# A two-step graph layer with top-p attention: U1 and U2 taken from PSUM inside the first body, a shorter first trial, 32 values looked at, last masks in quarters

**Profile.** The page is one execution under the profiler, slowest core; times in us unless marked ns, Lnnn a source line. Parts: engine busy times, 40 slices in busy tenths (PEclk is TensorE's granted clock), DMA queues, the critical chain, the costliest instruction groups (busy, mean ns, idle before and its releaser), DMA issues.

```text
span 1436.1 us, 29717 instructions
## 1 busy us (share of the span) xinstructions
PE 1229.3 (86%) x9162; PEld 1037.9 (72%) x9162; DVE 1288.7 (90%) x7002; ACT 921.2 (64%) x1974; POOL 354.1 (25%) x584
## 2 busy tenths in 40 slices
PE   7899999999997989997999796919894965929896
PEld 3677777777785977887888786818784765828796
DVE  5799889988984898999989999899999998999995
ACT  4887888788757555755575655636664635636764
POOL 0221232123200341313141220202332312312242
PEclk9999999999998999998999898959997997969998
DMA  5000000000021440412132131211412031211311
GB/s 204 1 2 2 2 2 2 2 2 2 2 97 48 151 184 11 182 49 96 54 139 96 48 134 60 97 48 49 144 49 96 16 129 49 86 59 50 144 49 48
DMA packets 16599, 96.49 MB, mean 67 GB/s; under 512 B 1251, under 2 KB 8930, under 8 KB 9730
## 3 DMA queue, kind: packets, MB, share of 16 engines
q1 hardware_dynamic: 16384, 94.14, 18.6%
HBM read 92.43 MB, written 1.70 MB: 66 GB/s over the span
## 4 chain that ended last, share of the span: by engine, by line
PE 44%; DVE 37%; ACT 11%; issue 5%; POOL 1%; DVEq 1%; DMA 0%; SPq 0%; ACTq 0%; POOLq 0%
PE bank L616 25%; DVE cand L833 13%; PE bank L595 11%; DVE junkC L890 8%; PE bank L550 5%; ACT E L691 4%; DVE E L1232 2%; ACT blkT L716 2%; ACT cand L686 2%; DVE sub L1054 2%; DVE E L1234 1%; PE bank L631 1%; DVE junkS L890 1%; DVE slots L953 1%; ACT S L691 1%
## 5 line engine op out<-in xcount | busy, mean ns | idle before, releaser
L716 ACT ACTIVATE blkT<-bank 128x512 f32<-128x512 f32 (+1 forms) x728 | 406.7, 565 | 283.0 <-PE bank L595 279.0
L833 DVE MAX8 cand<-E 128x8 f32<-128x32 f32 (+1 forms) x2992 | 404.4, 192 | 37.2 <-ACT E L667 22.7
L616 PEld LDWEIGHTS bank<-X,blkT 128*128 128x128 f32 x2704 | 330.3, 192 | 107.8 <-ACT blkT L716 76.3
L616 PE MATMUL bank<-X,blkT 128*128 128x129 f32 (+1 forms) x2704 | 377.5, 282 | 13.9 <-ACT blkT L716 12.7
L595 PE MATMUL bank<-ident,S 128*128 128x128 f32 x1560 | 243.3, 276 | 16.0 <-POOL S L447 14.2
L595 PE MATMUL bank<-ident,E 128*128 128x128 f32 x1144 | 182.1, 284 | 81.9 <-DVE E L1234 81.9
L890 DVE SCALAR_TENSOR_TENSOR junkC<-cand,st 128x128 f32<-128x128 f32 (+2 forms) x390 | 241.1, 626 | 2.4
L616 PE MATMUL bank<-YF,blkT 128*128 128x128 f32 x1352 | 193.0, 287 | 43.1 <-ACT blkT L716 43.1
L616 PEld LDWEIGHTS bank<-YF,blkT 128*128 128x128 f32 x1352 | 172.5, 199 | 74.7 <-ACT blkT L716 63.6
L550 PE MATMUL bank<-kT,Q 64*128 64x512 f32 (+1 forms) x728 | 197.2, 614 | 7.9 <-ACT E L667 7.6
L595 PEld LDWEIGHTS bank<-ident,E 128*128 128x128 f32 x1144 | 142.8, 148 | 84.0 <-DVE E L1234 82.8
(11 more groups left out here) (222 smaller groups left out, 1336.2 us busy)
## 6 DMA issues: line engine op xcount, KB each, us to landing
S<-in_adj_dram SPq DMA_DIRECT2D x50, 1663.5 KB, 7.0
S<-in_adj_dram SPq DMA_DIRECT2D x2, 1455.6 KB, 8.1
X<-in_x_dram SPq DMA_DIRECT2D x6, 256.0 KB, 4.1
out_dram<-H SPq DMA_DIRECT2D x1, 1408.0 KB
S<-in_adj_dram SPq DMA_DIRECT2D x2, 194.9 KB, 9.9
u_in<-in_L_gnn_U_dram SPq DMA_DIRECT2D x4, 64.0 KB, 9.5
out_dram<-H SPq DMA_DIRECT2D x1, 128.0 KB
w_in<-in_L_gnn_W_dram SPq DMA_DIRECT2D x2, 32.0 KB, 2.0
```

The costliest lines, as they stand in the source:

```text
L616: m = pe.matmul(bank[int(u.acc)][:, 0:width], blkT[:, slot, b * P:(b + 1) * P], rhs[:, j, 0:width], start=(j == 0), stop=(j == NT - 1))
L716: act.activation(blkT[:, slot, 0:w], BLK[early][slot][:, 0:w], ACT.Copy).then_inc(blk_done, 1)
L833: v.max(cand[:, par, xx, 8 * r:8 * r + 8], E[where_e[self.s, self.p]][:, xx, r * w:min((r + 1) * w, N)]).then_inc(s_max, 1)
```

**Timings so far.**

| | before |
|---|---|
| median time | 1439.35 us (1435.52 to 1441.99, 3 runs) |
| profiled execution: time, span | 1437.9 us, 1436.1 us |
| mean granted TensorE clock | 0.934 |
| TensorE busy | 1229.3 us (86%) |
| VectorE busy | 1288.7 us (90%) |
| ScalarE busy | 921.2 us (64%) |
| GpSimd busy | 354.1 us (25%) |

**Task.**

```python
def _top_p_attention(X, W1, W2, W3):
    q = X @ W1.T @ W2.T
    k = X @ W3.T
    probs = jax.nn.softmax(q @ k.T / TAU, axis=-1)
    idx = jnp.argsort(-probs, axis=-1)
    sp = jnp.take_along_axis(probs, idx, axis=-1)
    cs = jnp.cumsum(sp, axis=-1)
    keep_sorted = cs - sp < TOP_P
    ...
    A = probs * mask
    return A / jnp.maximum(A.sum(-1, keepdims=True), 1e-12)
...
R = S + jnp.eye(N, dtype=X.dtype)
R = R / R.sum(-1, keepdims=True)
for n in range(STEPS):
    A = _top_p_attention(Xa, W1, W2, W3)
    Xf = R @ Xf
    Xa = A @ Xa
    Z = Z + Xf @ U1[n].T + Xa @ U2[n].T
h = X + Z
mu = h.mean(-1, keepdims=True)
var = jnp.mean((h - mu) ** 2, axis=-1, keepdims=True)
return (h - mu) / jnp.sqrt(var + LN_EPS) * ln_g + ln_b
...
x = _layernorm(x + _L0_gnn_ref(x, adj, ...), axis=-1)
```

**Change tried.** The constant of ranks of the first trial in the second step is 3 and not 5, and ScalarE takes the exponentials of the candidates in three pieces with three sums and not in two. The path `level` looks at 4 x 8 values and not 5 x 8. ScalarE copies the turned U1 and U2 at step 4 of the first body and not before it. For the last pair of the second step, the mask over a row is made in four quarters, and TensorE waits for the quarter that a chunk needs.

```diff
--- before.py
+++ after.py
@@ -39,7 +39,7 @@
     COARSE = [6, 6]
     FINE = [0, 3]
 
-    FIRST, RANKS = 3, 5
+    FIRST, RANKS, RANKS_0 = 3, 5, 3
     FACT = [[float(np.exp(g / 2 ** (k + 1))) for k in range(c + f)] for g, c, f in zip(LOG_RANGE, COARSE, FINE)]
     SLACK = 2e-6
     BIG = 1e30
@@ -48,7 +48,7 @@
     MW = NP // MATCH
     SLOTS = PARTS * 8
     SUB = 16
-    LOOKS = 5
+    LOOKS = 4
     AIM = 20.0
     K_FULL = 42
     QUARTERS = 4
@@ -61,6 +61,8 @@
 
 
     START_R, TURN_R = 2, 8
+
+    UT_AT = 4
     STEP_R = [4, 3] * 6 + [0]
 
     EARLY = (NT - 4) // CH, (NT - 2) // CH
@@ -248,6 +250,7 @@
         negm = sb("negm", [P, 2, 2])
         csum = sb("csum", [P, 2, 2])
         csum_low = sb("csum_low", [P, 2, 2])
+        csum_mid = sb("csum_mid", [P, 2, 2])
         Zh = sb("Zh", [P, 2, 2, 2])
         junkC = sb("junkC", [P, 2, max(NC)])
         slots = sb("slots", [P, 2, SLOTS])
@@ -324,6 +327,7 @@
         max_ready = sem("max_ready")
         e_ready = sem("e_ready")
         a_ready = sem("a_ready")
+        a_quarter = sem("a_quarter")
         diag_ready = sem("diag_ready")
         blk_ready = sem("blk_ready")
         blk_done = sem("blk_done")
@@ -583,10 +587,13 @@
             def turn(g, early):
                 u, c, slot = seq_unit[g], seq_chunk[g], seq_slot[g]
                 if c == 0:
-                    if u.kind == "A":
+                    if u.kind == "A" and not (u.s and u.pair == NPAIR - 1):
                         pe.wait_ge(a_ready, 2 * (u.s * NPAIR + u.pair) + u.x + 1)
-                    else:
+                    elif u.kind == "R":
                         pe.wait_ge(diag_ready, u.n + 1)
+                if u.kind == "A" and u.s and u.pair == NPAIR - 1:
+
+                    pe.wait_ge(a_quarter, MATCH * u.x + (c * BANK + CW[c] - 1) // MW + 1)
                 if seq_before[g] >= 0:
                     pe.wait_ge(blk_done, seq_before[g] + 1)
                 src = E[where_e[u.s, u.pair]][:, u.x, :] if u.kind == "A" else S[:, u.src, :]
@@ -675,12 +682,10 @@
                     store_logits(0, 0, c - 2)
             store_logits(0, 0, NCH - 2)
             store_logits(0, 0, NCH - 1)
-            act.wait_ge(u_turned, 1)
-            act.activation(UT[:, :, :], bank[7][:, :].rearrange("p (n d) -> p n d", n=2 * STEPS), ACT.Copy).then_inc(u_emptied, 1)
 
             def exp_candidates(gp, s, xx):
                 par = gp % 2
-                pieces = [(0, 8, csum)] if s == 0 else [(0, RANKS, csum), (RANKS, 8, csum_low)]
+                pieces = [(0, 8, csum)] if s == 0 else [(0, RANKS_0, csum), (RANKS_0, RANKS, csum_mid), (RANKS, 8, csum_low)]
                 for lo, hi, total in pieces:
                     c = cand[:, par, xx, 0:NC[s]].rearrange("p (n k) -> p n k", k=8)[:, :, lo:hi]
                     act.activation(c, c, ACT.Exp, bias=negm[:, par, xx:xx + 1], scale=1.0,
@@ -786,6 +791,9 @@
                         empty_out(u)
                     if 0 <= i - b.off < len(b.seqs):
                         empty_block(b.seqs[i - b.off], b.early)
+                    if b is bodies[0] and i == UT_AT:
+                        act.wait_ge(u_turned, 1)
+                        act.activation(UT[:, :, :], bank[7][:, :].rearrange("p (n d) -> p n d", n=2 * STEPS), ACT.Copy).then_inc(u_emptied, 1)
                     if i in b.emit:
                         store_logits(*b.emit[i])
                     m = i - b.off - b.look
@@ -920,11 +928,11 @@
                 def scratch(xx):
                     return junkC[:, xx, 0:n]
 
-                def leading(xx):
-                    return c(xx).rearrange("p (n k) -> p n k", k=8)[:, :, 0:RANKS]
-
-                def leading_scratch(xx):
-                    return junkC[:, xx, 0:n // 8 * RANKS].rearrange("p (n k) -> p n k", k=RANKS)
+                def leading(ranks):
+                    return lambda xx: c(xx).rearrange("p (n k) -> p n k", k=8)[:, :, 0:ranks]
+
+                def leading_scratch(ranks):
+                    return lambda xx: junkC[:, xx, 0:n // 8 * ranks].rearrange("p (n k) -> p n k", k=ranks)
 
                 link(v.tensor_tensor(two(Z), Zh[:, par, :, 0], Zh[:, par, :, 1], ALU.add))
                 z = two(Z)
@@ -934,7 +942,9 @@
                 link(v.tensor_scalar(two(THR), z, LEAST_SHARE[s] * fact[0] / NP, None, ALU.mult))
                 link.post(v.tensor_tensor(two(BUDGET), two(BUDGET), two(DROPZ), ALU.add))
                 if s:
-                    trials(link, leading, leading_scratch, fact[0:FIRST], fact[FIRST])
+                    trials(link, leading(RANKS_0), leading_scratch(RANKS_0), fact[0:1], fact[1])
+                    link.post(v.tensor_tensor(two(BUDGET), two(BUDGET), csum_mid[:, par, :], ALU.add))
+                    trials(link, leading(RANKS), leading_scratch(RANKS), fact[1:FIRST], fact[FIRST])
                     link.post(v.tensor_tensor(two(BUDGET), two(BUDGET), csum_low[:, par, :], ALU.add))
                 trials(link, c, scratch, fact[FIRST if s else 0:C], fact[C] if F else 1.0)
                 up = fact[C - 1] / (fact[C] if F else 1.0)
@@ -1226,10 +1236,27 @@
                             link(v.tensor_tensor(gone[:, :, :, :].rearrange(flat), gone[:, :, :, :].rearrange(flat),
                                                  wide(two(TSTAR), 8 * MATCH), ALU.mult))
                         for xx in range(2):
+                            def take_out(k):
+                                back = e[:, xx, k * MW:(k + 1) * MW][:, ::-1]
+                                link.post(v.match_replace(back, gone[:, xx, k, :], back, 0.0))
+
+                            def mask_quarter(k):
+                                piece = e[:, xx, k * MW:(k + 1) * MW]
+                                v.scalar_tensor_tensor(out=piece, in0=piece, scalar=one(TSTAR, xx), in1=piece, op0=ALU.is_ge,
+                                                       op1=ALU.mult, accum_out=part[:, xx, k:k + 1]).then_inc(a_quarter, 1)
+
+                            if s and p == NPAIR - 1:
+                                before = link.n
+                                take_out(0)
+                                for k in range(MATCH):
+                                    if k + 1 < MATCH:
+                                        take_out(k + 1)
+                                    dve.wait_ge(s_tie, before + k + 1)
+                                    mask_quarter(k)
+                                continue
                             if s:
                                 for k in range(MATCH):
-                                    back = e[:, xx, k * MW:(k + 1) * MW][:, ::-1]
-                                    link.post(v.match_replace(back, gone[:, xx, k, :], back, 0.0))
+                                    take_out(k)
                                 dve.wait_ge(s_tie, link.n)
                             v.scalar_tensor_tensor(out=e[:, xx, :], in0=e[:, xx, :], scalar=one(TSTAR, xx), in1=e[:, xx, :],
                                                    op0=ALU.is_ge, op1=ALU.mult, accum_out=one(SUM, xx)).then_inc(a_ready, 1)
@@ -1278,7 +1305,11 @@
                     if gp >= 2:
                         q = gp - 2
                         dve.wait_ge(sums_ready, a_unit[q // NPAIR, 2 * (q % NPAIR) + 1].k + 1)
-                    dve.wait_ge(a_ready, 2 * gp + 2)
+                    if s and p == NPAIR - 1:
+                        dve.wait_ge(a_quarter, 2 * MATCH)
+                        link(v.tensor_reduce(two(SUM), part[:, :, 0:MATCH], AX.X, ALU.add))
+                    else:
+                        dve.wait_ge(a_ready, 2 * gp + 2)
                     link(v.tensor_tensor(two(SUM), two(SUM), two(LEAST), ALU.max))
                     v.reciprocal(a_inv[:, par, :], two(SUM)).then_inc(inv_ready, 1)
```

**Forecast.** ScalarE was taken to bound the start, TensorE most of the middle and the end, VectorE about 846 to 1290 us. Terms -3.5 - 1.5 - 3 + 5 gave -3 us: 1436 us, range 1429 to 1444.

**After the run.** Change in run time: -0.41%.

| | before | after |
|---|---|---|
| median | 1437.2 us (1435.52 to 1441.99, 9 runs) | 1431.37 us (1428.73 to 1435.25, 9 runs) |
| ratio | 1 | 0.9959, 95% interval 0.9944 to 0.9973 |
| profiled execution: time, span | 1437.9 us, 1436.1 us | 1431.37 us, 1429.3 us |
| granted clock, mean | 0.934 | 0.937 |

The change makes the kernel 5.9 us faster (1437.2 x 0.0041; the interval gives 3.9 to 8.0 us). The time lies inside the range that was forecast, but the whole hides parts of both signs, and two of them are larger than forecast.

A forecast was written before the change was run, and what follows sets the result against it.

The forecast's parts named there:

- The start gives 3.5 us: Kernel start: with U1 and U2's copy moved, exponentials begin at about 28.5 us, not 32.39; counted as -3.5 us.
- The third piece on ScalarE costs 5 us, the shorter trial wins 1.5: Per row-tile pair: 26 more ScalarE pieces of 0.37 us, about +5 us; shorter VectorE trials, -1.5 in five pairs.
- One look fewer saves 0.6 us in five tiles, 3 us: Hard rows' looks where VectorE binds: a match-replace and a maximum saved, 0.6 us in each of five tiles, -3.
- the strongest way to the slower side: Shorter list or three-rank trial fails; a tile needs the full 3328-column search, 15 us or more: about 1452 us.
- The last masks in quarters bring nothing: Last rows: TensorE arrives still multiplying, without idle time, so no gain; quarters cost VectorE some 0.6 us with slack.

**Why the prediction was right, and where its sizes were off.**

The measured main cause: ScalarE no longer waits for the turned U1 and U2 before the first exponentials. With that copy moved alone the kernel took 1431.96 us against 1438.38 (0.9949, 0.9936 to 0.9961), a gain of 7.3 us, as much as the whole change's 5.9 (3.9 to 8.0). Of the rest, each measured in the kernel before by itself, the short trial with its third piece on ScalarE lost 3.5, and 32 values looked at in place of 40 gave 5.9; the last masks in quarters gave nothing that shows. These sizes come from ratios over timed rounds, each with about 2 us of uncertainty; the medians alone give 6.4, 4.1 lost and 4.3. The forecast of 3 us faster had the sign and the signs of all its terms right, and the time lies inside its range, 2.4 us from the lower end.

- **"The start gives 3.5 us": right mechanism, too small.** The prediction read that the maxima were ready at 28.4 us and the exponentials began at 32.39, and subtracted the copy, which comes back later. With the copy alone moved, VectorE's first search for thresholds starts 3.35 us earlier and its third 4.58, and the timing says 7.3 (5.6 to 9.2). What was left out is TensorE. Before, it stood 3.52 us before its first product, and that product (8 instructions) took 2.09 us, where the same ones take 1.16 after. Granted clock (the last column but two) over 33 to 44 us, before and then after:

```profile
33.00:44.00 11.00, 6.89 (x30) 4.47 (x32) 3.72 (x24) 10.39 (x17) 0.00 (x0) 0.84 0.01 2
```

```profile
33.00:44.00 11.00, 10.56 (x64) 6.42 (x64) 7.61 (x50) 9.51 (x17) 0.00 (x0) 1.00 0.01 2
```

  0.84 against 1.00: behind the idle time lay a stretch at the lower of the two levels (1.2 GHz) as well. The Trainium skill says under "TensorE: Matmul & The Clock Gate", Part 1, that the default state is the throttled one and activity releases it. These two traces agree: 0.84 behind a wait of 3.52 us, 1.00 where that wait is gone. But it is not always won. In the whole change with the trial undone the same stretch reads 0.84 again, though the copy is moved and TensorE's longest idle time there before it slows is 1.74 us, and its third search leads by 2.6 us and not by 5.3:

```profile
33.00:44.00 11.00, 9.44 (x46) 5.25 (x48) 7.54 (x45) 9.06 (x16) 0.00 (x0) 0.84 0.00 1
```

  The whole change with its last masks made whole also reads 0.84 there and leads by 2.5. So of four traces with the copy moved two show the larger lead (4.6 and 5.3 us) and two the smaller. A second stretch of this kind lies where the first step ends. There the lead of the kernel with the copy alone moved grows from 4.5 to 6.1 us (search 12 to 13), as the trace of before runs at 0.83 and the other at 1.00, before and then with the copy moved:

```profile
385.00:395.00 10.00, 8.10 (x45) 6.00 (x43) 8.66 (x52) 6.34 (x15) 2.14 (x3) 0.83 0.01 2
379.00:394.00 15.00, 13.10 (x90) 9.37 (x88) 13.30 (x71) 11.15 (x22) 3.63 (x3) 1.00 0.01 2
```

  None of the four traces with the copy moved has the second stretch, and three of the four with the copy in its old place have it. That the copy causes it is not shown.

- **"The third piece on ScalarE costs 5 us, the shorter trial wins 1.5": right sign and right sum; each term measured larger.** The forecast net was +3.5, and with the trial and its pieces alone the kernel lost 3.5 us (1.0024, 1.001 to 1.0038). The pieces without the short trial cost 6.9 us (1.0048, 1.0035 to 1.0061), so the trial itself gave back about 3.4. The 6.9 contain VectorE's additions, which the prediction counted with the trial, and the interval begins at 5.0, so that its terms were too small is likely and not certain. Of the price of one more piece, taken as 0.37 us, the groups by form show 0.38 in activations (548 + 669 - 836 ns) and some part of a 0.19 read: per pair ScalarE's stretch grew by 0.8 and not by 0.74. The Trainium skill, "VectorE: DVE Perf Modes", section on the TRN2 errata, says that ScalarE pays a fixed extra latency on each instruction that reads SBUF, whatever its size; the rows agree in kind, since 520 elements in two activations take 1217 ns where one took 836. The larger part of the loss is made in the pairs where ScalarE binds: with the pieces alone the start of the search falls back by 3.7 us from 541 to 889 us, and 2.2 more lie behind that. Where VectorE binds the kernel with the short trial wins 3.2 us back.

- **"One look fewer saves 0.6 us in five tiles, 3 us": right per tile, short in sum.** A look is 0.71 us shorter, as forecast but for 0.1, and there are six (24 maxima before), one of them in the first pair of the second step. Alone the 32 values gave 5.9 us (4.0 to 7.8; 4.3 by the medians). 3.5 to 4.3 of that are shown by the timeline of a look; the remainder is not. The trace after has the same five looks from 615 us on (15 maxima, three each) and 7010 instructions on VectorE beside 7002: 18 fewer in six looks, 13 additions and 13 for the quarters. That accounts for all of them, so no tile fell to the full search: the strongest way to the slower side did not happen, and what it would have cost stays unmeasured.

- **"The last masks in quarters bring nothing": right.** With the masks whole again the ratio is 0.996 (0.9944 to 0.9976) against 0.9959. Before the change VectorE had been 1.8 us ahead of TensorE at the last rows (mask done at 1404.15, first block turned at 1405.93), so making its first part earlier finds nobody waiting.

- **The sum.** The parts, the start's the largest and most mis-sized, would add to -7.3 + 3.5 - 5.9 = -9.7 (some 3 us either way), and the whole measured -5.9 (3.9 to 8.0). The two intervals overlap, and the medians alone give -6.6 beside -5.8, so a shortfall of the three parts is not clear of noise. That the forecast of -3 came this near is partly luck: its gains at the start and in the looks were each about half of what was measured. If there is a shortfall, one reason for it is seen after the long waits of TensorE. Before and in the changed kernel with the trial undone, the 8 us behind the wait for the mask that ends at 1290 (1280) us, and a stretch of 25 us some 55 us later, by granted clock:

```profile
1289.98:1298.00 8.02, 8.02 (x59) 8.02 (x60) 7.84 (x11) 5.08 (x14) 0.00 (x0) 0.81 0.01 4
1345.00:1370.00 25.00, 21.41 (x171) 20.61 (x172) 24.21 (x64) 20.28 (x47) 7.02 (x15) 0.93 0.32 123
```

```profile
1279.93:1287.95 8.02, 8.02 (x51) 8.02 (x52) 7.85 (x11) 4.19 (x9) 0.00 (x0) 0.69 0.01 4
1337.00:1362.00 25.00, 20.94 (x158) 20.32 (x157) 22.94 (x52) 19.89 (x46) 5.59 (x11) 0.86 0.29 108
```

  TensorE had stood for 27.35 us in the first and 29.06 us in the second. Behind it, it was busy without a gap, at the low level for 3.0 of the 8 us in the one and for 5.0 in the other, and in the later stretch for 3.4 and 6.8 us more. If work takes twice as long at the lower level, the second kernel needs up to 2.7 us more by this (an estimate: half of 2.0 + 3.4), and from there to the last rows it did take 118.9 us (1279.93 to 1398.82) where the one before took 116.1 (1289.98 to 1406.04). What was won before that wait, TensorE paid back in part. That this explains the whole difference is not shown.

**What to carry to other kernels.**

Look first at waits in which an engine stands between two pieces of work that do not depend on each other: here a copy that was placed ahead of the exponentials, and needed only much later, was worth at least as much as any arithmetic that the change shortened. A trick that moves work from one engine to another has to be priced in each regime of the kernel: one more piece per row tile cost 6.9 us, most of it where ScalarE binds, and the shorter trial that it allows gave about 3.4 back. And mark the same event in every period of both traces; the differences show in which stretch a gain is made and in which it is lost, where shares and sums show neither. But take more than one trace of a kind: two kernels that do the same until the last pair stood up to 4.7 us apart here.

**What was not expected of the hardware.**

- ScalarE can take longer over fewer elements: 208 elements in 104 runs of two took 669 ns, 312 in runs of three took 548, 520 in runs of five 836. The run of two is the fourth and fifth of eight values. Whether its length or its place makes it slow is not shown.
- VectorE has gaps, the longest of 5.5 and 5.9 us below, in which it waits for nothing that the profile shows ("issue"), and some of them lie elsewhere in each kernel. VectorE's waits in the whole trace, before and then with U1 and U2 alone (us in total, times, longest):

```profile
DVE cand L833 <- issue: 13.8, 4, 5.5
...
DVE junkS L1043 <- issue: 6.4, 3, 3.2
```

```profile
DVE cand L835 <- issue: 13.8, 5, 5.9
DVE junkS L1045 <- issue: 7.1, 3, 3.9
```

  The second line of each is the first instruction of the path that a row takes only when it is hard, so it stands behind a taken branch. The Trainium skill, "Runtime: NRT & Kernel Launch", section "Instruction fetch mechanics", says that a taken branch to a page outside the present ones has to wait for a fetch; these rows fit that and do not prove it. A stretch of one trace can differ by 2 to 4 us through such gaps, which is as much as each smaller part of this change, so the parts were judged by the timed rounds. There is one trace of each kernel, so it is not shown whether a kernel has its gaps in the same places in every execution; if it has, they are in its times too, and part of a small gain, such as that of the 32 values, could be theirs.
